# The last 17 steps of the first search, placed between the query and value projections

### What does this kernel compute?

```python
Q, K, V = project(layernorm(x), ctx)            # Q, K with rotary positions
scores = einsum('bhqd,bhkd->bhqk', Q, K) * D ** -0.5 + rel_pos_bias[:, clip(|i - j|)]
scores = where(mask, scores, -1e9)
x = x + (softmax(scores) @ V) @ Wo
h = layernorm(x) @ weight @ aux_weight1 @ aux_weight2
out = x + tanh(h + bias)
```

### Which lines change?

The 17 steps that opened the attention block (half 0's steps 51 to 67 and half 1's steps 0 to 16) are placed in the projecting block: 68 steps instead of 51 are now spread evenly over the same 14 query items. ScalarE's copy of the row of maxima goes with them. The attention block begins with the scores of head 0.

```diff
 FIRST_SEARCH = {}
-for _j in range(TILES):
-    FIRST_SEARCH.setdefault(2 + _j * (QUERY_ITEMS - 2) // TILES, []).append(_j)
+for _j in range(TILES + SHIFT):
+    FIRST_SEARCH.setdefault(2 + _j * (QUERY_ITEMS - 2) // (TILES + SHIFT), []).append(_j)
...
                     for j in steps[k:k + 1]:
-                        search(j)
+                        search(0, j)
+                        if j >= TILES:
+                            search(1, j - TILES)
...
-            with_values(project_queries, 0, None, project_values, lambda j: seek(0, 0, j, 1))
+            with_values(project_queries, 0, None, project_values, lambda u, j: seek(0, u, j, 1))
...
-            def first_search(j):
-                seek_near(0, 0, j)
-                seek_far(0, 0, j)
+            def first_search(u, j):
+                seek_near(0, u, j)
+                seek_far(0, u, j)
...
-            _, seek = search_on_scalar(act, seeking)
+            take_row, seek = search_on_scalar(act, seeking)
+
+            def seek_and_row(u, j):
+                take_row(0, u, j)
+                seek(0, u, j)
...
-            with_values(None, 1, high, value_high, lambda j: seek(0, 0, j))
+            with_values(None, 1, high, value_high, seek_and_row)
...
-        def first_search(seek):
-            for j in range(SHIFT):
-                seek(0, 0, TILES + j)
-                seek(0, 1, j)
...
-            first_search(lambda h, u, j: seek(h, u, j, 1))
             for s in range(LAG):
                 scores(0, s, 1)
             through_heads(slot)
```

More of the change, by code:

```diff
@@ L778, in _ @@
             seeking.load_table(sp, scr, 0)
-            with_values(queries, 0, None, values, lambda j: None)
+            with_values(queries, 0, None, values, lambda u, j: None)
         @block.tensor
@@ L1074, in _ @@
                     normalise(POOL_NORMALISES[n])
-            with_values(None, 1, low, value_low, lambda j: None)
+            with_values(None, 1, low, value_low, lambda u, j: None)
             pool.wait_ge(s_valid, 16)
@@ L1301, in slot @@
                     seek(*search)
[L1303 to L1307, removed]
             for s in range(LAG):
@@ L1357, in slot @@
                     normalise(dve, attn, den, NORMALISE_AT.index(s), s_norm)
[L1359 to L1363, removed]
             for s in range(LAG):
```

### Where does the old version spend its time?

How to read it: one execution, slowest core, us unless ns; L and a number is a source line. 1 busy time by engine, 2 the same in 40 slices (tenths; PEclk the granted TensorE clock), 3 DMA queues, 4 the chain that set the end, 5 groups by cost and what they waited for, 6 DMA issues and landing times. The chain is left out here.

```text
span 1852.6 us, 48233 instructions
## 1 busy us (share of the span) xinstructions
PE 1778.6 (96%) x18614; PEld 1136.6 (61%) x18614; DVE 1750.6 (94%) x2765; ACT 1624.8 (88%) x3221; POOL 478.1 (26%) x422
## 2 busy tenths in 40 slices
PE   4897999999999999999999999999999999999997
PEld 1353666666666666666666666666666666666667
DVE  7897999999999999999999999999999999999995
ACT  3677999999999999999999999999999999999963
POOL 4743213222222212232222212132222212122320
PEclk9999999999999999999999999999999999999998
DMA  7674000000113000000113000000112000000100
GB/s 275 202 222 160 7 7 23 6 27 7 38 37 95 7 10 25 2 29 6 41 39 90 8 27 7 6 24 6 44 43 83 8 27 7 7 24 5 36 2 13
DMA packets 49063, 80.35 MB, mean 43 GB/s; under 512 B 6433, under 2 KB 27937, under 8 KB 48833
## 3 DMA queue, kind: packets, MB, share of 16 engines
q1 hardware_dynamic: 48832, 77.26, 13.2%
HBM read 58.71 MB, written 18.53 MB: 42 GB/s over the span
## 5 line engine op out<-in xcount | busy, mean ns | idle before, releaser
L1284 ACT ACTIVATE prob<-s_ps 128x512 f32<-128x512 f32 x1632 | 984.5, 621 | 116.5 <-DVE s_ps L1323 105.3
L1334 DVE TENSOR_TENSOR prob_lo<-prob 128x1024 bf16<-128x1024 f32 (+1 forms) x816 | 866.9, 1065 | 31.5 <-ACT prob L1284 27.4
L425 ACT ACTIVATE words<-a_ps 128x512 bf16<-128x512 f32 x1392 | 843.3, 613 | 11.7 <-PE a_ps L390 9.7
L1254 PE MATMUL o_ps<-values,prob 128*128 128x129 f16 x6528 | 787.5, 221 | 5.1 <-DVE prob_lo L1334 3.9
L1256 PE MATMUL o_ps<-values,prob_lo 128*128 128x65 f16 x6528 | 744.2, 193 | 0.0
L1254 PEld LDWEIGHTS o_ps<-values,prob 128*128 128x128 bf16 x6528 | 604.7, 98 | 210.0 <-issue 9.6
L1256 PEld LDWEIGHTS o_ps<-values,prob_lo 128*128 128x128 bf16 x6528 | 588.0, 98 | 187.0
L1387 POOL TENSOR_TENSOR prob_lo<-prob 128x512 bf16<-128x512 f32 x272 | 338.7, 1245 | 1250.1 <-DVE prob_lo L1334 1250.1
L1235 PE MATMUL s_ps<-q_hihi,k_hilo 128*128 128x512 f16 x1632 | 618.1, 379 | 4.2 <-ACT prob L1284 4.2
L390 PE MATMUL a_ps<-k_seek,q_seek 128*128 128x512 f16 (+1 forms) x1664 | 609.7, 372 | 11.1 <-PEq L554 6.5
L1236 PE MATMUL s_ps<-q_low,k_high 128*128 128x512 f16 x1632 | 618.2, 379 | 0.0
(11 more groups left out here) (131 smaller groups left out, 605.4 us busy)
## 6 DMA issues: line engine op xcount, KB each, us to landing
words<-bias_scr SPq DMA_DIRECT2D x16, 896.0 KB, 4.6
v_scr<-vst SPq DMA_DIRECT2D x13, 516.0 KB, 4.9
values<-v_scr SPq DMA_DIRECT2D x24, 258.0 KB, 2.8
k_scr<-parts SPq DMA_DIRECT2D x12, 512.0 KB, 4.0
k_hilo<-k_scr SPq DMA_DIRECT2D x48, 128.0 KB, 2.9
q_scr<-parts SPq DMA_DIRECT2D x8, 512.0 KB, 3.6
q_hihi<-q_scr SPq DMA_DIRECT2D x64, 64.0 KB, 2.3
ctxT<-in_ctxT SPq DMA_DIRECT2D x13, 256.0 KB, 5.7
```

Source lines behind the costliest of these rows:

```text
L425: act.activation(to, seeking.a_ps[:, bank(u, i), 0:w], ACT.Copy).then_inc(seeking.s_copy, 1)
L1254: pe.matmul(acc, prob_hi[:, buf(h, s), rows, 1], values[:, t, :], start=(place == 0 and r % 2 == 0), stop=False, skip_group_check=True)
L1284: act.activation(prob[:, buf(h, s), :], s_ps[:, s % S_BUFS, :], ACT.Exp, scale=1.0 / SCALE).then_inc(s_exp, 1)
L1334: dve.tensor_tensor(prob_lo[:, bufs, :], prob[:, bufs, :], prob_hi[:, bufs, :, 1], ALU.subtract).then_inc(s_lo, 1)
```

### How fast was the old version?

| | |
|---|---|
| time, median of 3 (lowest to highest) | 1854.41 us (1851.31 to 1854.6) |
| profiled execution: time, span | 1854.45 us, 1852.6 us |
| TensorE busy | 1778.6 us (96%) |
| VectorE busy | 1750.6 us (94%) |
| ScalarE busy | 1624.8 us (88%) |
| GpSimd busy | 478.1 us (26%) |
| mean granted TensorE clock | 0.994 |

### Faster or slower?

Change in run time: +0.73%.

The kernel became slower: 1868.05 us (1864.61 to 1868.45, 6 runs) against 1853.61 us (1851.31 to 1854.61, 6 runs), a ratio of 1.0073 with a 95% interval of 1.0063 to 1.0082. The profiled execution has a span of 1866.4 us, 13.8 us more than before.

The account below looks back on a forecast made before the run. VectorE was taken to set the projection stage's pace. Stage cost 3.5 + 1.5 + 1.5 = 6.5 us, less 3.4 and 1.0 saved, plus 1.0 for the clock: 3.1 us slower, 1857.5 us, range 1852.5 to 1862.5 us.

Parts of the forecast that it names:

- the three chances: Whole kernel: faster by over 0.2% had 0.14, within 0.2% had 0.40, slower by over 0.2% had 0.46.
- The step that failed: Projection stage: denser steps make TensorE wait more often for one of three PSUM buffers, estimated at 1.5 us.
- the pace-setter: Projection stage: VectorE sets the pace, busy 61.96 of 68 us, against ScalarE's 49.79 and TensorE's 59.82.
- The work itself: Projection stage: of 6.66 us moved VectorE work, 1.5 fall into early holes, 1.7 into the tail, leaving 3.5 us.
- The last item: End of the projection stage: extra ScalarE copies stand ahead of the last query's high part, costing 1.5 us.
- The opening of attention: Start of attention: first scores wait only for query loads, saving 3.4 us; Exp table load in idle time saves 1 more.
- The clock: First scores of attention: after some 10 us of TensorE idleness they meet the 1.2 GHz level, about 1 us given back.

### Why was the prediction wrong?

The direction held: slower was given 0.46, the largest of the three chances. The size did not: 1857.5 us was forecast, with 1862.5 as the upper end, and 1868.05 came.

**The main cause.** The denser search puts five pieces into most items, where three or four stood, against three PSUM buffers. The last pieces wait, mostly for ScalarE's copies, and the projection of the next item, which needs none of these buffers, stands behind them in TensorE's list, so VectorE gets its input late. With TensorE alone reordered (next projection ahead of the fourth piece), the changed kernel's 13 items went from 75.41 to 63.42 us and its time from 1868.05 to 1855.5 us: 12.0 us of the stage hung on that order. In the kernel before (1852.8 us in the same series), with nothing moved and only the 51 steps packed as densely, the time rose to 1864.88 us; with the reordering as well it was 1853.28.

**The step that failed.** The prediction had the mechanism (TensorE waits more often for one of three buffers) and put 1.5 us on it; 12.0 us of the stage hung on it. The term was put down as if two or three copies had to be waited for in the whole stage. With five pieces in a row against three buffers a wait comes in every one of the 13 items, up to 1.44 us long, and TensorE's waits for search buffers grew from 3.1 to 13.9 us. What stands behind the waiting piece was not asked either: it is the next item's projection, some 2 us of work that has to be done before VectorE can go on. The prediction also took VectorE for the pace-setter and so asked how much work it gets. It was the pace-setter only as long as its input came early; it had 3.9 us of idleness in those items before and 15.7 after. (It read a copy as about 0.6 us from seven that took 3.63 us; that is 0.52 each, which changes little.)

**The work itself.** Moving 6.66 us of VectorE's work was to cost 3.5 us in the items. With TensorE reordered, the items are 2.7 us longer than before (63.42 against 60.72), which is near, but not by the way that was predicted: VectorE is busy there for 57.18 us against 56.82, only 0.36 more for 14 instructions more, and the other 2.3 us are idleness. Its largest maxima ran shorter, as these groups show, first before, then with TensorE reordered (count, then busy us and mean ns):

```profile
L466 DVE TENSOR_TENSOR words<-words 128x1024 bf16<-128x1024 bf16 x15 | 18.2, 1213 | 0.2
```

```profile
L466 DVE TENSOR_TENSOR words<-words 128x1024 bf16<-128x1024 bf16 x18 | 13.7, 759 | 0.7
```

So the nearness of the number is in part luck. In the trace before, such a maximum at 109.86 us took 1.52 us, beside a GpSimd product of 1.12 us that had begun at 109.72; one at 120.44 us, with none beside it, took 0.68 us. That the neighbour is the cause was not tested.

**The last item.** Extra ScalarE copies ahead of the last query's high part were to cost 1.5 us. From the last item's start to the attention block it is 7.72 us, 1.30 more than before, and the trace after shows these copies:

```profile
174.90 1.69 ACT L425 ACTIVATE words<-a_ps 128x512 bf16<-128x512 f32 x3
...
176.48 0.62 ACT L977 ACTIVATE parts<-rot 128x512 f16<-128x512 f32 x1
```

VectorE has the input of the high part ready at 175.15 us, yet ScalarE starts on that part at 176.48, behind the copies and 3.42 us into the item; before, it started 2.11 us into the item, 0.04 us after its input. The difference of 1.31 us is the whole of it: this term was right in cause and size.

**The opening of attention.** 3.4 us for the missing search plus 1.0 for the table of the exponential were to be saved, and 1.0 lost to the clock. From the block's start to the first exponential it is 6.03 us instead of 11.05, 5.02 saved. These lines of the timeline after show both parts:

```profile
180.79 1.28 ACT L1284 ACT_TABLE_LOAD   x1 [3.69 <-PEq L554]
...
185.74 0.61 PE L1236 MATMUL s_ps<-q_hihi,k_hilo 128*128 128x512 f16 x1 [9.79 <-DMA q_low<-q_scr]
...
186.81 0.60 ACT L1284 ACTIVATE prob<-s_ps 128x512 f32<-128x512 f32 x1 [4.74 <-PE s_ps L1237]
...
190.84 1.58 ACT L1284 ACTIVATE prob<-s_ps 128x512 f32<-128x512 f32 x3 [0.87 <-DVE s_ps L1318]
```

The first score starts 4.96 us after the block, when q_low has landed, instead of 8.94: 3.98 saved. The table is loaded at the block's start, with ScalarE idle, not 1.3 us ahead of the first exponential, and the way from score to exponential shrinks from 2.11 to 1.07 us. The Trainium skill, page "ScalarE: Activation LUTs", section "What ACT_TABLE_LOAD costs", gives about 1283 ns for the load alone, the same for every set of tables; the traces have 1.28 us in either place.

**The clock.** The scores did meet the lower level: the matmul at 185.74 takes 0.61 us where 0.38 is usual, and the granted clock from 180.78 to 186.81 is 0.50, 1.2 GHz. The predicted loss of 1 us is there too, behind the first exponential. The first four stand 0.85 us apart, each behind its score, where they ran back to back before, and the fifth starts 4.03 us after the first (190.84 against 186.81) instead of 3.04. The trace before:

```profile
173.78 2.06 ACT L1284 ACTIVATE prob<-s_ps 128x512 f32<-128x512 f32 x4
...
176.82 1.58 ACT L1284 ACTIVATE prob<-s_ps 128x512 f32<-128x512 f32 x3 [0.98 <-DVE s_ps L1323]
```

That is 0.99 us lost. Most of it lasts: the last exponential starts 1638.45 us after the first, against 1637.56 before. With only the 51 steps packed more densely, where the search still opens attention, the fifth stays at 3.04. With the changed kernel's TensorE reordered, the last exponential is 1.18 us later than before, and yet the time from the first exponential to the end is as before (1678.7 against 1678.8 us), because what lies behind the last exponential took 40.0 us there and 41.3 before, at a granted clock of 0.92 against 0.89. Why that end is shorter stays open.

**What lies before the moved steps.** 2.06 us of the profiled difference arise ahead of item 2, in instructions that neither kernel changes; in the four other kernels that were run this start lay 1.4 to 2.4 us later than in the trace of before as well. What the rows show there is the granted clock: from 56 to 58 us it was 1.00 before and 0.60 after, and from 84 to 86 us 0.83 before and 0.50 after. Whether this is chance of the one trace of before, or comes with the changed programs, stays open.

### What carries over to other kernels?

Before packing more instructions into an engine that works through its list in order, count how many of them in a row need a slot of a ring, and compare that with the ring's depth; then look at what stands behind them and who is waiting for it. A wait for a buffer is cheap only where nothing behind it is needed soon: here TensorE's waits grew by 10.8 us over 13 items, and putting the needed work ahead of them gave 12.0 us back. Feeding the slowest engine early (here: the next item's projection ahead of the last search pieces) made the dense placing free, but the changed kernel with the same order was still not faster than the old one (1855.5 against 1852.8 us, 0.1% slower at the edge of the noise): of the time saved at the opening, 4.8 us in that run, 2.7 were paid in the items and 2.2 between the last item's start and the attention block.

### What did the runs show of the hardware?

In one item the clock fell behind waits for buffers. In the kernel after, TensorE was busy for 2.29 of the 4 us from 128 to 132 us, and then its granted clock fell to 0.50 in the middle of the stage:

```profile
128.00:130.00 2.00, 1.40 (x5) 0.30 (x4) 1.22 (x3) 2.00 (x5) 1.65 (x1) 1.00 0.00 0
130.00:132.00 2.00, 0.89 (x2) 0.40 (x3) 1.90 (x5) 1.16 (x3) 0.00 (x0) 0.87 0.00 0
132.00:134.00 2.00, 2.00 (x4) 0.95 (x3) 0.45 (x1) 0.65 (x2) 1.15 (x1) 0.50 0.00 0
```

```profile
131.11 0.39 PE L390 MATMUL a_ps<-k_seek,q_seek 128*128 128x512 f16 x1 [1.44 <-DVE near_top L448]
...
131.33 1.75 PE L790 MATMUL even_ps<-xT,wq 128*128 128x512 f32 x2
```

The longest wait there, 1.44 us, is for a buffer that VectorE reads. The item before has one of the same length (ahead of the piece at 124.15 us), and the clock stayed at 1.00 there: that the waits alone bring the clock down isn't shown.

The item begun at 126.29 us took 8.53 us, the longest of all; its counterpart with TensorE reordered took 6.37 us at a granted clock of 1.00. The projection pair at 131.33 took 1.75 us instead of 1.02, so the clock has a part, not measured by itself, in the 12.0 us by which the 13 items shrank when TensorE was reordered. The Trainium skill, page "TensorE: Matmul & The Clock Gate", section "A second HAM failure mode: psum-queue depth-cycling", tells of a kernel whose short idle times between matmul groups, as it cycles through PSUM banks, make the clock swing between its two levels. These rows agree with it as far as one fall and return of the clock in one of the 13 items goes; no repeated swinging shows in them.
